# Residual convolution block: the last image's second half is signalled, relued and stored bank by bank

## What was changed

For half 1 of image N-1 only, TensorE signals after each of the two banks, ScalarE relus each bank in its own activation of 392 elements per partition, and SyncE issues one store for each bank. The final wait on `stored[1]` rises by 16 for the extra store. All other images and halves are as before.

```diff
+        last_bank, last_copy = sem("last_bank"), sem("last_copy")
...
             def store(n, half):
+                if is_step(n, N - 1) and half == 1:
+                    for side in range(2):
+                        sp.wait_ge(last_copy, side + 1)
+                        sp.dma_start(out_rows[n][:, half, side:side + 1],
+                                     out_sb[:, half, side:side + 1]).then_inc(stored[half], 16)
+                    return
                 wait(sp, out_ready, 2 * n + half + 1)
                 sp.dma_start(out_rows[n][:, half], out_sb[:, half]).then_inc(stored[half], 16)
...
             for half in range(2):
-                sp.wait_ge(stored[half], 16 * N)
+                sp.wait_ge(stored[half], 16 * (N + half))
...
             def relu_out(n, half):
                 j0, j1 = HALF2[half]
+                if is_step(n, N - 1) and half == 1:
+                    act.wait_ge(stored[half], 16 * n)
+                    for side in range(2):
+                        act.wait_ge(last_bank, side + 1)
+                        nc.scalar.activation(out_sb[:, half, side], psum[:, half, EVEN + side, 0:(j1 - j0) * WQ],
+                                             ACT.Relu).then_inc(last_copy, 1)
+                    return
                 act.wait_ge(outer[2], 2 * n + half + 1)
...
                 for i, bank in ((0, EVEN), (3, ODD)):
                     ins = sum_products(conv, half, i, bank, passes_of(conv, i, b), True)
-                ins.then_inc(outer[conv], 1)
+                    if conv == 2 and half == 1 and is_step(n, N - 1):
+                        ins.then_inc(last_bank, 1)
+                if not (conv == 2 and half == 1 and is_step(n, N - 1)):
+                    ins.then_inc(outer[conv], 1)
```

## What the kernel has to compute

```python
x: (32, 64, 56, 56) float32
identity = x
out = relu(bn(conv3x3(x, w1), g1, b1, m1, v1))
out = bn(conv3x3(out, w2), g2, b2, m2, v2)
return relu(out + identity)
```

## Where the time went without the edit

| what | us |
|---|---|
| median of 3 runs (589.43 to 589.86) | 589.64 |
| the profiled execution's own time | 589.92 |
| its span | 588.2 |
| PE busy | 569.0 (97%) |
| DVE busy | 551.6 (94%) |
| ACT busy | 494.3 (84%) |
| PE's share of the chain that ended last | 92% |

### One profiled run, no edit

One profiled execution on the slowest core, in us unless ns is written; L12 is line 12 of the kernel. 1 busy time (PEld: TensorE's weight loads), 2 busy tenths in 40 slices (PEclk: granted clock), 3 DMA queues, 4 the chain that ended last, 5 costly groups with the idle time before them and its releaser, 6 DMA issues.

```text
span 588.2 us, 9134 instructions
## 1 busy us (share of the span) xinstructions
PE 569.0 (97%) x3090; PEld 551.9 (94%) x3090; DVE 551.6 (94%) x476; ACT 494.3 (84%) x763; POOL 46.3 (8%) x52
## 2 busy tenths in 40 slices
PE   6769999999999999999999999999999999999997
PEld 3669999999999999999999999999999999999996
DVE  5789999999999999999999999999999999999984
ACT  4678898888889888889888888988888988888885
POOL 6700000000000000000000000000000000000000
PEclk9789999999999999999999999999999999999999
DMA  8345554454554435555444555444554544441012
GB/s 286 103 113 143 142 161 147 102 151 141 150 158 144 140 107 148 159 141 161 146 105 146 141 155 154 146 132 116 150 156 141 168 144 112 137 142 55 28 56 109
DMA packets 31680, 79.90 MB, mean 136 GB/s; under 512 B 2609, under 2 KB 19121, under 8 KB 31665
## 3 DMA queue, kind: packets, MB, share of 16 engines
q1 hardware_dynamic: 26912, 66.11, 31.0%
q0 software_dynamic: 4608, 13.31, 14.7%
q10 hardware_dynamic: 144, 0.29, 0.2%
HBM read 54.01 MB, written 25.69 MB: 135 GB/s over the span
## 4 chain that ended last, share of the span: by engine, by line
PE 92%; ACT 1%; DVE 1%; DMA 1%; issue 1%; POOL 1%; ACTq 0%
PE psum L676 92%; DMA x_inner<-x_dram 1%; POOL w_mat L217 0%; DVE x_lo L404 0%; DVE t_outer L442 0%; ACT h_hi L557 0%; ACT x_hi L537 0%; ACT z L567 0%; DVE ti_lo L450 0%; POOL out_sb L190 0%; ACT z L566 0%; ACT out_sb L595 0%; ACT psum L547 0%; ACT ti_hi L557 0%; DVE psum L418 0%
## 5 line engine op out<-in xcount | busy, mean ns | idle before, releaser
L676 PE MATMUL psum<-x_hi,w_hi 128*128 128x392 f32 (+2 forms) x512 | 178.5, 349 | 9.9 <-DVE x_lo L404 9.9
L676 PE MATMUL psum<-x_hi,w_lo 128*128 128x392 f32 (+2 forms) x512 | 175.4, 343 | 0.0
L676 PE MATMUL psum<-x_lo,w_hi 128*128 128x392 f32 (+2 forms) x512 | 175.1, 342 | 0.0
L418 DVE TENSOR_TENSOR psum<-psum,z 128x784 f32<-128x784 f32 (+1 forms) x128 | 127.2, 994 | 18.2 <-PE psum L676 11.1
L676 PEld LDWEIGHTS psum<-x_hi,w_hi 128*128 128x128 f32 x512 | 97.2, 190 | 16.5 <-issue 10.4
L676 PEld LDWEIGHTS psum<-x_lo,w_hi 128*128 128x128 f32 x512 | 97.2, 190 | 0.5
L676 PEld LDWEIGHTS psum<-x_hi,w_lo 128*128 128x128 f32 x512 | 97.1, 190 | 0.5
L595 ACT ACTIVATE out_sb<-psum 128x784 f32<-128x784 f32 x64 | 52.9, 827 | 48.6 <-PE psum L676 48.6
L676 PE MATMUL psum<-ti_hi,w_hi 128*128 128x392 f32 x256 | 89.6, 350 | 1.9 <-ACT psum L547 1.9
L676 PE MATMUL psum<-h_lo,w_hi 128*128 128x392 f32 x256 | 87.3, 341 | 0.0
L676 PE MATMUL psum<-h_hi,w_hi 128*128 128x392 f32 x256 | 87.2, 341 | 0.0
(11 more groups left out here) (66 smaller groups left out, 812.4 us busy)
## 6 DMA issues: line engine op xcount, KB each, us to landing
x_sb<-x_dram SPq DMA_DIRECT2D x32, 814.0 KB, 5.0
out_dram<-out_sb SPq DMA_DIRECT2D x64, 392.0 KB, 2.8
x_inner<-x_dram SPq DMA_DIRECT2D x32, 406.0 KB, 3.3
x_inner<-x_dram POOLq DMA_DIRECT2D x32, 406.0 KB, 5.1
z<-w_dram ACTq DMA_DIRECT2D x1, 288.0 KB, 3.9
out_sb<-w_dram SPq DMA_DIRECT2D x1, 288.0 KB, 6.3
bn<-params_dram SPq DMA_DIRECT2D x1, 132.0 KB, 3.7
```

Source lines behind the costliest of these rows:

```text
L418: nc.vector.tensor_tensor(psum[:, half, EVEN:ODD + 1, 0:width], t1, z[:, half, :, 0:width], ALU.add).then_inc(joined[conv], 1)
L676: ins = nc.tensor.matmul(psum[:, half, bank, first:first + (j1 - j0) * WQ], w[:, i, far, :], moving, start=not onto and at == 0, stop=at = ...
```

## Measured

Change in run time: -0.19%.

The change makes the kernel a little faster: 588.25 us median (587.83 to 588.84, 16 runs) against 589.42 (588.87 to 590.01, 16 runs) for the kernel before on the same chips. The ratio is 0.9981, with a 95% interval of 0.9973 to 0.9988; that is 1.1 us, between 0.7 and 1.6; the two medians differ by 1.17.

What follows compares the result with a forecast made beforehand. The prediction took the end as an uncovered serial tail of relu, issue and landing. Its terms, 0.3 + 0.55 + 0.2 = 1.05 us off 589.64, gave 588.6 us, between 588.25 and 589.2.

Steps and rivals of the forecast that it cites:

- its larger chance: Whole kernel: a time within 0.2% (1.18 us) of before counts as same, chance 0.61; faster 0.35, slower 0.04.
- the end is a serial chain of relu, issue and landing: After the last matmul: relu, store issue and landing follow serially, covered by no other work; span ends at 588.2 us.
- the relu gives 0.3 us: Last relu: reads 392 elements per partition instead of 784, so about 0.3 us leaves the tail.
- half the bytes give 0.55 us: Last store's transfer: it halves from about 1.1 us of data movement, so 0.55 us goes.
- a shorter issue gives about 0.2 us: Last store's issue, 534 ns before: half the pieces may save some 0.2 us; the least sure term.
- the last part hardly queues: Last half store, issued near 584.65: first byte at about 585.65 to 585.8, when earlier bytes end at 585.65.
- The strongest way to the other side: Last three stores: fixed DMA-engine costs or short stores landing no sooner leave only the relu's 0.3 us, less extra instructions.
- the extra waits and the extra activation: Extra instructions: they reduce the relu's gain; adding 0.4 us at program start or end gives 589.8 us; slower 0.04.

## Afterwards

### Why the prediction was right

The main cause of the measured outcome is the shorter serial tail behind the last matmul: 3.11 us instead of 4.14 to the end of the span, so 1.03 us of the 1.1 us (0.7 to 1.6) by which the time fell. A second profile of each kernel gave the same tail within 0.01 us. The prediction put the gain at 1.05 us and the time at 588.6 us. The gain was met; the time, 588.25 us, lies exactly on the lower bound of the predicted range (588.25 to 589.2). Most of that distance is the level from which the prediction subtracted: 589.64 us, the median of 3 runs, where 16 runs gave 589.42. About 0.1 us more fell than the tail explains. It lies within the measurement's interval, and no cause was found for it. The fall of 0.19% also stayed just short of the 0.2% at which the prediction drew its line between the same and faster, as its larger chance said; with an interval of 0.12 to 0.27% that side of the line was luck.

That the end is a serial chain of relu, issue and landing: right for the kernel before. With only the relu split, the tail was 3.80 us; with only the store split, 3.88. The two alone give 0.34 and 0.26, and 0.09 was lost in the second case because its relu began 0.11 us behind the last matmul instead of 0.02. Without that loss they give 0.69 together, where both changes together give 1.03. The other 0.34 us comes from having both: only a relu of its own lets the first bank be stored while the last six matmuls run, so that its bytes leave the tail. In the changed kernel the chain is no longer the only limit, since the bytes of the last three stores move in one stretch without a gap.

That the relu gives 0.3 us: right. It took 497 ns for 392 elements and 823 for 784, so 0.33 us.

That half the bytes give 0.55 us: right. By the packet records of the traces, the bytes of a whole store took 1.21 us from the first packet's start to the last one's end, and those of the last half store, unhindered in a run that left out the first bank's store, 0.67, so the term is 0.53 us. It was to be had only by the overlap just told.

That a shorter issue gives about 0.2 us: right for the issue, which went from 534 ns to 343, but the term was too small for what changed. The first byte followed the issue's start by 1.19 us for a whole store (584.96 to 586.15) and by 0.85 for the unhindered half store (584.10 to 584.95), so the store's first byte comes 0.34 us sooner. Counted from the end of the issue, it comes 0.66 and 0.50 us later. The Trainium skill, "DMA: Bandwidth & Descriptors", section "Latency and other measured facts", gives about 600 ns to the first byte for this way of issuing; counted from the end of the issue, the trace's two values lie on either side of it, and counted from its start both are longer.

That the last part hardly queues: this step failed, by a small amount. With the first bank's store left out, the last store landed in 1.9 us and the tail fell to 2.91; with it, 2.1 us and 3.11. So 0.2 us is lost to the bytes of the first bank, which themselves waited for half 0's (half 0 is the image's first half, stored just before). With 196 KB more ahead, the tail grew by 0.54 us, the full time of those bytes. This miss and the one before it are one: the prediction let the last store's first byte come 1.0 to 1.15 us behind its issue, just when the queue would be free; it was ready 0.85 us behind it, and then had to wait. So 0.14 us more from the earlier first byte and 0.2 us lost in the queue nearly cancel: 0.33 + 0.53 + 0.34 - 0.2 = 1.0 us, beside the 1.03 measured and the 1.05 predicted.

The strongest way to the other side, a fixed cost that keeps short stores from landing sooner, did not come: a whole store took 2.8 us, an unhindered half store 1.9. Nor did the extra waits and the extra activation cost anything that the traces of the whole change show: from the last matmul to the last relu passed 0.02 us, and from the end of that relu to its store's issue 0.03, in both kernels.

One thing about reading: the two first spans, 588.23 and 586.87 us, differ by 1.36 us, and 0.33 of it is scatter ahead of the tail. The kernel with only the relu split had a span of 587.05 us, which looks like nearly the whole gain, because its last matmul happened to end at 583.25. A second profile of the unchanged kernel started its last matmul at 583.03 instead of 583.74 and had a span of 587.51. A change that acts only at the end is to be measured from the last instruction that it leaves alone, and with a span that is not rounded to 0.1 us.

### What to carry to other kernels

Behind the last matmul of a pipelined kernel comes a chain that nothing covers, and splitting its last piece pays once for each link that becomes shorter, but fully only if the first part of every link can run under the last matmuls. The gain with the activation alone (0.34 us) and with the store alone (0.26 us) made up only a little over half of what both gave together (1.03 us). Before splitting further, look at the row of bytes: here it has no gap left, and even with the first bank's store left out altogether the tail was only 0.2 us shorter. The next gain would have to move half 0's store earlier, which was not tried.

### What the runs showed of the hardware that was not expected

- The time from a store's issue to its first byte depended on the store's size: 0.85 us for 128 pieces of 1,568 bytes, 1.19 us for 256 of them. Of the difference of 0.34 us, 0.19 is the longer issue. Splitting gained more than the bytes it took out.
- Behind the last byte the landing took about 0.4 us for both sizes (584.10 + 1.91 - 585.63 for the unhindered half store, 584.96 + 2.80 - 587.37 for the whole one, by the packet records). That was the smallest of the three parts of each store, behind the way to the first byte and the bytes themselves.
- An additional store adds 16 small packets: 48 under 512 bytes with three stores, 32 with two. The Trainium skill, "DMA: Bandwidth & Descriptors", section "Why a DMA increments its semaphore by 16 and not by 1", says that each of the engines which share a transfer ends with a write to the semaphore; the count agrees. No run sets their cost apart.
- An activation split in two costs 0.17 us more in sum (2 x 497 - 823 ns); here the first part was hidden.
